# A gated ternary feed-forward stage on Trainium2: the gate made by ScalarE's Silu from PSUM, in place of tanh and a VectorE product

## What was changed

ScalarE applies its Silu function straight to the gate's PSUM bank and writes the gate to SBUF. VectorE's first pass is gone, and one factor is made without its 0.5 and without waiting for the other. The gate's PSUM bank is free for TensorE once ScalarE is done (`silu_done`); only the up product still waits for VectorE (`h_done`). ScalarE waits in addition for `hq_done` of the tile two before, as it now writes the hidden buffer in that tile's place. Names of tiles and semaphores change with it.

```diff
@@ TensorE
                 if i:
-                    pe.wait_ge(self.h_done, i)
+                    pe.wait_ge(self.silu_done, i)
                 for bank, wt, done in ((self.pg, self.wg, self.gate_ready), (self.pu, self.wu, self.up_ready)):
+                    if bank is self.pu and i:
+                        pe.wait_ge(self.h_done, i)
                     for n in range(2):
                         for k in range(KD):
@@ ScalarE
-                act.wait_ge(self.factors_done, i + 1)
+                act.wait_ge(self.factors_done, 2 * i + 2)
                 act.wait_ge(self.gate_ready, i + 1)
-                nc.scalar.activation(self.th[:, par, :], self.pg[:], ACT.Tanh, scale=self.hgs[:, par:par + 1]).then_inc(self.tanh_done, 1)
+                if i >= 2:
+                    act.wait_ge(self.hq_done, i - 1)
+                nc.scalar.activation(self.gate[:, par, :], self.pg[:], ACT.Silu, scale=self.gs[:, par:par + 1]).then_inc(self.silu_done, 1)
@@ VectorE
-                dve.wait_ge(self.tanh_done, i + 1)
-                nc.vector.scalar_tensor_tensor(self.hg[:, par, :], self.th[:, par, :], 1.0, self.pg[:], ALU.add, ALU.mult).then_inc(self.gate_read, 1)
-
-                dve.wait_ge(self.gate_read, i + 1)
+                dve.wait_ge(self.silu_done, i + 1)
                 dve.wait_ge(self.up_ready, i + 1)
-                nc.vector.scalar_tensor_tensor(self.hg[:, par, :], self.pu[:], self.prod[:, par:par + 1], self.hg[:, par, :], ALU.mult, ALU.mult).then_inc(self.h_done, 1)
+                nc.vector.scalar_tensor_tensor(self.hg[:, par, :], self.pu[:], self.prod[:, par:par + 1], self.gate[:, par, :], ALU.mult, ALU.mult).then_inc(self.h_done, 1)
@@ VectorE, factors
-                nc.vector.tensor_scalar(self.hgs[:, par:par + 1], sc[:, par, 0:1], wscale[:, 0:1], 0.5, ALU.mult, ALU.mult).then_inc(self.gs_done, 1)
-
-                dve.wait_ge(self.gs_done, i + 1)
-                nc.vector.tensor_scalar(self.prod[:, par:par + 1], sc[:, par, 0:1], wscale[:, 1:2], self.hgs[:, par:par + 1], ALU.mult, ALU.mult).then_inc(self.factors_done, 1)
+                nc.vector.tensor_scalar(self.gs[:, par:par + 1], sc[:, par, 0:1], wscale[:, 0:1], None, ALU.mult).then_inc(self.factors_done, 1)
+                nc.vector.tensor_scalar(self.prod[:, par:par + 1], sc[:, par, 0:1], wscale[:, 1:2], None, ALU.mult).then_inc(self.factors_done, 1)
```

More of the change, by code:

```diff
@@ L2091, in __init__ @@
         self.xm, self.xq, self.xqT = sb("xm", [P, 2, DM]), sb("xq", [P, 2, DM], BF16), sb("xqT", [P, 2, KD, P], BF16)
-        self.th = self.hg = self.hm = sb("hidden", [P, 2, HID])
+        self.gate = self.hg = self.hm = sb("hidden", [P, 2, HID])
         words = sb("hq_hqT", [P, 2, 2 * HID], BF16)
@@ L2098, in __init__ @@
         self.am, self.sc, self.rs = [sb(n, [P, 2, 2]) for n in "am sc rs".split()]
-        self.hgs, self.prod, self.downs = [sb(n, [P, 2]) for n in "hgs prod downs".split()]
+        self.gs, self.prod, self.downs = [sb(n, [P, 2]) for n in "hgs prod downs".split()]
         sem = sh.sem
-        (self.loaded, self.x_quant, self.xqT_ready, self.xqT_copied, self.gs_done, self.gate_ready, self.up_ready, self.tanh_done, self.gate_read,
+        (self.loaded, self.x_quant, self.xqT_ready, self.xqT_copied, self.gate_ready, self.up_ready, self.silu_done,
          self.h_done, self.hq_done, self.hqT_ready, self.hqT_copied, self.downs_done, self.out_ready, self.x_scaled, self.h_scale, self.x_scale,
          self.h_scaled, self.factors_done) = [sem("b_" + n) for n in (
-             "loaded x_quant xqT_ready xqT_copied gs_done gate_ready up_ready tanh_done gate_read h_done hq_done hqT_ready hqT_copied downs_done "
+             "loaded x_quant xqT_ready xqT_copied gate_ready up_ready silu_done h_done hq_done hqT_ready hqT_copied downs_done "
              "out_ready x_scaled h_scale x_scale h_scaled factors_done").split()]
```

## The program it belongs to

```python
def _quant_weight(w):
    scale = jnp.mean(jnp.abs(w)) + EPS
    return jnp.clip(jnp.round(w / scale), -1.0, 1.0), scale
def _quant_act(x):
    s = jnp.max(jnp.abs(x), axis=-1, keepdims=True) / 127.0 + EPS
    return jnp.clip(jnp.round(x / s), -128.0, 127.0), s
def _qlinear(x, w):
    wq, ws = _quant_weight(w)
    xq, xs = _quant_act(x)
    return jnp.einsum('bsi,oi->bso', xq, wq) * xs * ws
gate = jax.nn.silu(_qlinear(x, w_gate))      # 256 -> 1024
up = _qlinear(x, w_up)                       # 256 -> 1024
return _qlinear(gate * up, w_down)           # 1024 -> 256
# and then: x = _layernorm(x + this)
```

## Where the time went without the edit

| | us |
|---|---|
| median of three runs | 1163.27 |
| the profiled execution, slowest core | 1156.43 |
| its span in the trace | 1154.6 |
| busy TensorE / VectorE / ScalarE / GpSimd in the span | 993.7 / 938.3 / 673.0 / 839.5 |
| 1109.0 to 1154.6 (this stage), 45.6 us: busy TensorE / VectorE / ScalarE | 23.3 / 30.2 / 16.7 |
| granted TensorE clock in the stage's five stretches | 0.66, 0.54, 0.65, 0.74, 0.50 |

### One profiled run, no edit

How to read it: one execution, slowest core, us unless ns; L and a number is a source line. 1 busy time by engine, 2 the same in 40 slices (tenths; PEclk the granted TensorE clock), 3 DMA queues, 4 the chain that set the end, 5 groups by cost and what they waited for, 6 DMA issues and landing times. The chain is left out here.

```text
span 1154.6 us, 17463 instructions; the slowest of 8 cores (1147.3 to 1154.6 us)
## 1 busy us (share of the span) xinstructions
PE 993.7 (86%) x6722; PEld 738.3 (64%) x6722; DVE 938.3 (81%) x982; ACT 673.0 (58%) x1110; POOL 839.5 (73%) x502
## 2 busy tenths in 40 slices
PE   4589989999998999899989999998998967867134
PEld 1256667767776877677777767776886845745012
DVE  3289889888989898999889989988988736747976
ACT  2675686578558855975687578558765313313223
POOL 0387799789978996999799879978998813221611
PEclk9789999999999999999999999999999978879556
DMA  5400150026001401230141015001600224100000
GB/s 136 147 1 1 29 183 1 1 72 186 1 17 59 147 1 38 92 92 1 38 120 64 1 39 182 2 19 38 196 12 1 66 81 135 37 1 1 0 1 18
DMA packets 39875, 65.12 MB, mean 56 GB/s; under 512 B 21616, under 2 KB 28528, under 8 KB 35056
## 3 DMA queue, kind: packets, MB, share of 16 engines
q1 hardware_dynamic: 39792, 64.01, 18.3%
HBM read 60.07 MB, written 3.93 MB: 55 GB/s over the span
## 5 line engine op out<-in xcount | busy, mean ns | idle before, releaser
L1032 POOL TENSOR_TENSOR m_h<-m_h,m_c_b 128x1024 f32<-128x1024 f32 x255 | 598.3, 2371 | 85.5 <-DVE m_h L1134 85.3
L1134 DVE TENSOR_TENSOR_SCAN m_h<-arena,m_bu 128x1024 f32<-128x1024 f32 x256 | 570.6, 2270 | 38.9 <-PE m_bu L497 37.7
L842 ACT ACTIVATE arena<-m_delta,m_a_neg 128x504 f32<-128x504 f32 x512 | 335.0, 710 | 50.0 <-DVE m_h L1134 50.0
L497 PE MATMUL m_bu<-arena,m_duT 64*128 64x256 f32 x2048 | 273.4, 401 | 33.2 <-DVE m_h L1134 32.9
L521 PEld LDWEIGHTS m_y<-m_ident,m_h 128*128 128x128 f32 x2048 | 232.8, 143 | 72.0 <-issue 61.8
L521 PE MATMUL m_y<-m_ident,m_h 128*128 128x128 f32 x2048 | 273.9, 277 | 0.0
L497 PEld LDWEIGHTS m_bu<-arena,m_duT 64*128 64x128 f32 x2048 | 186.9, 190 | 90.1 <-DVE m_h L1134 52.6
L1051 POOL TENSOR_TENSOR arena<-m_ident,m_bT 128x1024 f32<-128x1024 f32 x32 | 61.3, 1915 | 21.0 <-ACT m_bT L911 21.0
L575 PE MATMUL m_bank_q<-m_w_in,m_xg 128*128 128x128 f32 x512 | 63.2, 277 | 2.5 <-DVE m_sz L1183 2.5
L575 PEld LDWEIGHTS m_bank_q<-m_w_in,m_xg 128*128 128x128 f32 x512 | 60.1, 193 | 3.0 <-DVE m_sz L1183 2.7
L661 PE MATMUL m_bank_q<-m_w_out,m_sz 128*128 128x256 f32 x224 | 53.0, 379 | 0.0
(11 more groups left out here) (335 smaller groups left out, 1333.6 us busy)
## 6 DMA issues: line engine op xcount, KB each, us to landing
m_c_b<-c_scr SPq DMA_DIRECT2D x32, 1024.0 KB, 6.8
m_xg<-in_xT SPq DMA_DIRECT2D x32, 128.0 KB, 3.6
m_xtok<-in_x SPq DMA_DIRECT2D x8, 512.0 KB, 7.0
m_cg<-in_cT SPq DMA_DIRECT2D x8, 512.0 KB, 5.3
w_ternary<-m_tern_w SPq DMA_DIRECT2D x8, 256.0 KB, 3.5
t_w<-w_ternary SPq DMA_DIRECT2D x2, 1024.0 KB, 8.3
m_w_in<-in_w_in SPq DMA_DIRECT2D x2, 512.0 KB, 6.2
m_tern_w<-in_w_fc SPq DMA_DIRECT2D x4, 256.0 KB, 3.3
```

The source lines that it names most:

```text
L497: last = nc.tensor.matmul(out, duT[rows, k % 3, tau, :], diag[rows, (4 * j + nq) % DIAG_RING, tau], start=True, stop=True)
L842: nc.scalar.activation(dA[:, block_no % DA_RING, :, n, :, 1:], by_tile(delta[:, k % DELTA_RING, :])[:, :, :, 1:], ACT.Exp, scale=a_neg[:, ...
L1032: nc.gpsimd.tensor_tensor(h[:, s % H_RING], h[:, s % H_RING], c_b[:, nq].rearrange("p n (h b t) -> p h b n t", h=2, t=P)[:, half], ALU.mul ...
L1134: nc.vector.tensor_tensor_scan(h[:, s % H_RING].rearrange("p b n t -> p (b n t)"), dA[:, block_no % DA_RING, half * 2:half * 2 + 2].rearra ...
```

## A guess before measuring

A circle of waits among TensorE, ScalarE and VectorE bounds the last stage. Tile gains of 0.9, 1.1, 2.0 and 2.6 us, about 6.6, less half a 1.28 us table load, give 6 us: 1163.3 to 1157 us, range 1150 to 1164.

## Timing with the edit

New time over old: 0.9941, so faster.

Over 18 runs of each kernel, the kernel after took 1151.70 us at the median and the kernel before 1158.93 us. The ratio is 0.9941, with a 95% interval of 0.9928 to 0.9955. That is 6.8 us less (5.2 to 8.3), as 0.59% of 1158.93.

The account below looks back on a forecast made before the run.

Parts of the forecast that it names:

- What bounds the stage: Last stage, 1109 to 1154.6 us: no engine full; a circle of waits through TensorE, ScalarE's tanh and two VectorE passes sets time.
- The gate product moved ahead of VectorE's last pass: Last stage: the gate half of TensorE's 3.5 us, about 1.75 us, can run before VectorE's product is done.
- The first tile: Last stage, first tile: only 0.9 us won, as the up product isn't ready sooner; half a 1.28 us table load subtracted.
- The second tile: Last stage, second tile: another 1.1 us won, since ScalarE's own queue of three operations then sets the Silu.
- The third and fourth tiles: Last stage: about 2.0 and 2.6 us won; in the fourth, VectorE's wait for the down product (1.89 us) comes forward.
- The sum: Whole kernel: gains of about 6.6 us less half a table load give 6 us, or 0.5%.
- The absolute time: Whole kernel: from 1163.3 to 1157 us, range 1150 to 1164, as runs of the kernel before differ by 7 us.
- The strongest way to the other side: Last stage: table loads around each Silu, eight times 1.28 us on the chain, gains gone into them, about 1167 us.

## Afterwards

### Why the prediction was right in its direction and its mechanism, and where its terms were off

The main cause of the gain of 0.59% (6.8 us of 1158.93) is the VectorE pass that is gone. It stood in a circle of waits of the last stage (TensorE's eight products of gate and up, ScalarE's function, VectorE's two passes, then TensorE again), and with a pass of the same cost put back into the changed kernel the stage grew from 36.4 us to between 41.5 and 41.9. The stage took 43.1 us before and 36.4 after as the mean of eight cores, and the 6.7 us between them split into two parts that the runs show:

- **3.7 us are three passes of 1.24 us, in the second, third and fourth tiles.** With TensorE kept at its full clock in these tiles by useless products in its waits, and the order of waits left as it was, the stage took 40.2 us with tanh and two passes and 36.4 us with Silu and one, on all eight cores. The first tile's pass gave nothing, since the load of Silu's tables took its place: VectorE's first hidden product (its pass over up) started 7.1 us into the stage in both kernels.
- **3.0 us are waits for TensorE that went away.** Two separate runs without Silu reached the same 40.2 us from 43.1: one that let the gate product start earlier (40.3 as a mean), and one that only filled TensorE's waits with useless products (40.2). The changed kernel has both ways out: a VectorE that is done sooner and a gate product that waits for ScalarE only. With Silu but the old wait, the stage took 36.4 us on two cores, whose eight products took 1.89 us in the third and fourth tiles, 36.9 on one, and 38.9 to 39.0 us on five, where the third tile's eight took 3.57. So, with Silu in place, the new wait is worth 2.5 us at half the clock and nothing at the full one, 1.6 us as the mean of eight cores.

Point by point:

- **What bounds the stage: right.** The forecast named the circle from TensorE's gate and up products through ScalarE and VectorE's passes back to TensorE. In the stage's chain of work that ended last, TensorE's gate, up and down products held 32% before and 10% after.
- **The gate product moved ahead of VectorE's last pass: right only where TensorE ran at its lower clock.** The forecast counted it, with the down product behind it, in the third and fourth tiles. With Silu and the full clock it gave nothing.
- **The first tile, 0.9 us won and half a table load (0.64 us) lost: mis-sized.** Measured: nothing won. The load stands behind ScalarE's wait of 1.54 us for the gate product, and not inside it. With the load moved ahead of the stage the first hidden product came 0.7 to 0.8 us earlier. So the missing pass alone is worth 0.7 to 0.8 us in this tile, and the load took all of it back.
- **The second tile, 1.1 us: right**, at 1.2.
- **The third and fourth tiles, 2.0 and 2.6 us: too small**, at 2.5 and 3.2 on the two slowest cores, one of each kernel, and 2.8 and 2.7 as the mean of eight. This term was walked with the durations of the kernel before. There the eight products took 3.57 us in both tiles (2.8 in the second, which the forecast's 3.5 for every tile passes over) and the first two down products 1.4 and 1.9. In the changed kernel the third tile's eight still took 3.39 us on the slowest core, but the fourth's took 2 x 1.04 and each of the first two down products 1.04, so VectorE did not wait for TensorE again before the last tile's down product. The forecast held TensorE's clock as given. In the changed kernel TensorE waited less and ran faster; that the shorter waits are what raised its clock fits the run with filled waits, but no run shows it for this kernel by itself.
- **The sum, 6 us: close, 0.7 us under the stage's 6.7 us as the mean of eight cores.** On the two slowest cores it was 7.0: 0.3 us too much credit in the first tile, after the half load, and 1.2 us too little in the others. The interval of the measured ratio allows 5.2 to 8.3 us.
- **The absolute time, 1157 us with 1150 to 1164:** measured 1151.70. Of the 5.3 us between them 4.3 are the start of the sum, since the kernel before took 1163.27 us over three runs and 1158.93 over eighteen.
- **The strongest way to the other side, a table load around every Silu: not so.** The stage had one load. ScalarE's copies and scalings between the Silus took no other. The Trainium skill, "ScalarE: Activation LUTs", section "Table sets: the hidden batching unit", says that cheap functions such as copy and identity are in every set; the trace agrees, with 1 load for 4 Silus and the 10 copies and scalings between the first and the last of them.

The Trainium skill, "ScalarE: Activation LUTs", section "What ACT_TABLE_LOAD costs", gives about 1283 ns for the load and another 1380 ns of drain for every switch. The trace has the 1283 ns, but the Silu started 0.01 us after the load's end (1116.39 + 1.28 against 1117.68), and ScalarE's wait for the gate product ahead of it was 1.54 us with the load and 1.56 without. The 16 loads within the scan of the kernel before, where ScalarE was at work, say the same: each began at most 0.03 us after the instruction before it had ended, and the next began at most 0.02 us after the load. Here the measurement decides: no drain came on top.

What stays open is why some cores had the full clock at a given tile and others half, in one execution of one program. The runs show that it happens, and none varied it by itself.

### What to carry to other kernels

When a pass is taken out of a circle of waits, walk the circle tile by tile, and price TensorE's blocks at both of its clock levels: in the kernel before its clock was at the lower level behind waits of 2.0 and 3.3 us and at the upper one when they were filled, so a shorter circle may give back clock as well as waits. A function that needs its own tables should have them loaded in idle time ahead of its stage, as a load left to its default place stood behind the wait for the data and cost 0.7 to 0.8 us here. Releasing a buffer earlier pays only where its producer ends last: here, with Silu, 2.5 us on cores where TensorE ran at half its clock and nothing where it ran at the full one.

### What the runs showed of the hardware

**Useless work made the kernel faster.** In the kernel before, TensorE had no instruction for the 3.2 us ahead of the fourth tile's eight products. The granted clock was 0.84 in that wait and 0.50, the lower level of 1.2 GHz, in the products, which took 3.57 us. With the waits filled by small products the clock stayed at 1.00, 2.4 GHz, the products took 1.90 us, and the stage was 3.0 us shorter on average and the same within 0.02 us on all eight cores (whole kernel 0.9975 of its time, 0.9959 to 0.9991). The Trainium skill, "TensorE: Matmul & The Clock Gate", section "What's actually happening", says that the throttled state is the default and activity releases it; the trace agrees, 0.50 after a wait and 1.00 with it filled.

**One program, several lengths by core.** With Silu and the old wait, seven of the eight cores of one execution took either 36.4 or 39.0 us for the same stage, and the eighth 36.9. The kernel after took 36.43 to 36.46 us on every core, though its third tile's eight products took from 2.09 to 3.39 us. Where TensorE is off the chain, its clock does not show in the stage's length.

**Silu itself cost what tanh cost.** Silu took 1099 ns on 128x1024 values from PSUM and tanh 1098 ns; the difference was the one load of tables, 1283 ns.
